# Splitting the first weights between two tiles, with idle products on TensorE and a later decode of the down weights

### What is the reference?

```python
# sparse MLP: the half of s that is smallest in magnitude is set to zero in each row
s = silu(ln(x) @ w_gate.T)          # w_gate, w_up 1376 x 512
s[topk(-abs(s), 688)] = 0
x = x + (s * (ln(x) @ w_up.T)) @ w_down.T
# quantized FFN: 4-bit codes, zero points and scales by groups of 128 rows, inner size 1792
x = x + (silu(ln(x) @ deq(gate)) * (ln(x) @ deq(up))) @ deq(down)
x = x + attention(ln(x))            # 32 heads of 16, 2 sequences of 512
x = x + ffn(ln(x))                  # the same FFN again
```

### What was edited?

At the opening ScalarE and VectorE treat weight slabs and tiles 0 and 1 in turn. TensorE transposes tile 1 in the middle of the projection of tile 0. It also runs 40 products of the identity with itself into a bank that nobody reads: 12 when the identity is there, 20 when x has landed, 8 behind the first transposes. In the first FFN chunk one chunk of down weights is decoded in each of all 14 blocks (`LATE`), and 14 chunks ahead of it.

```diff
--- before.py
+++ after.py
@@ -77,7 +77,7 @@
     SG = HB * FB
     N_GU = 2 * HB * QC
     N_D = FB * (H // CW)
-    LATE = FB - 4
+    LATE = FB
     HD1 = HD + 1
     DOWN_PARTS = ((P, slice(0, 3)), (P, slice(3, 6)), (P, slice(6, 9)), (P, slice(9, AB - 1)), (AR, slice(AB - 1, AB)))
     DP = len(DOWN_PARTS)
@@ -667,12 +667,20 @@
                     act.activation(scratch16[:, j, :], v_abs[n % 2][:, j, :], ACT.Sign, scale=-1.0, bias=cur[:, j:j + 1],
                                    accum_out=signs[:, j:j + 1]).then_inc(cut_counted, 1)
 
-            for t in range(2):
-                fill_x(t)
-            for loaded, stage, dst in ((wg_loaded, gate_stage, ga), (wu_loaded, up_stage, ua)):
-                for hb in range(HB):
-                    act.wait_ge(loaded[hb], 16)
-                    act.activation(dst[0][:, hb, :], stage[:, hb, :], ACT.Copy, scale=WS).then_inc(wa_hi, 1)
+            def weight_high(m, hb):
+                loaded, stage, dst = ((wg_loaded, gate_stage, ga), (wu_loaded, up_stage, ua))[m]
+                act.wait_ge(loaded[hb], 16)
+                act.activation(dst[0][:, hb, :], stage[:, hb, :], ACT.Copy, scale=WS).then_inc(wa_hi, 1)
+
+            weight_high(0, 0)
+            weight_high(0, 1)
+            fill_x(0)
+            weight_high(0, 2)
+            weight_high(0, 3)
+            weight_high(1, 0)
+            fill_x(1)
+            for hb in range(1, HB):
+                weight_high(1, hb)
             def down_part(i):
 
                 if i == 0:
@@ -901,14 +909,22 @@
                 w = min(4, AB - 4 * g)
                 fill([q[:, 4 * g:4 * g + w, :] for q in ha_t], w * P, bank)
 
-            for t in range(2):
-                normed(t)
-                fill_x(t)
-            for i, (stage, dst) in enumerate(((gate_stage, ga), (up_stage, ua))):
-                for hb in range(HB):
-                    dve.wait_ge(wa_hi, HB * i + hb + 1)
-                    dve.scalar_tensor_tensor(dst[1][:, hb, :], stage[:, hb, :], WS, dst[0][:, hb, :],
-                                             ALU.mult, ALU.subtract).then_inc(wa_lo, 1)
+            def weight_low(m, hb):
+                stage, dst = ((gate_stage, ga), (up_stage, ua))[m]
+                dve.wait_ge(wa_hi, HB * m + hb + 1)
+                dve.scalar_tensor_tensor(dst[1][:, hb, :], stage[:, hb, :], WS, dst[0][:, hb, :],
+                                         ALU.mult, ALU.subtract).then_inc(wa_lo, 1)
+
+            normed(0)
+            weight_low(0, 0)
+            fill_x(0)
+            weight_low(0, 1)
+            normed(1)
+            weight_low(0, 2)
+            weight_low(0, 3)
+            fill_x(1)
+            for hb in range(HB):
+                weight_low(1, hb)
             def start(n):
                 dve.wait_ge(ga_abs, 2 * n + 2)
                 dve.tensor_scalar(cur[:, :], sums[:, n, :], GUESS / IA, None, ALU.mult).then_inc(cut_ready, 1)
@@ -1482,11 +1498,26 @@
                     part(g, out1)
                 rows(GB)
 
+            ident16 = ident[:, :].bitcast(F16)
+
+            def keep_busy(n):
+
+                for _ in range(n):
+                    pe.matmul(ps[:, DO, 0:2 * P], ident16[:, 0:P], ident16, start=True, stop=True)
+
             pe.wait_ge(const_ready, 1)
-            for t in range(2):
-                normed(t)
+            keep_busy(12)
+            pe.wait_ge(x_loaded[0], 16)
+            keep_busy(20)
+            normed(0)
+            keep_busy(8)
             pe.wait_ge(tr_lo, 1)
-            project(ga, 0, 0).then_inc(ga_full, 1)
+
+            def second_tile(hb):
+                if hb == 1:
+                    normed(1)
+
+            project(ga, 0, 0, second_tile).then_inc(ga_full, 1)
             pe.wait_ge(tr_lo, 2)
             project(ga, 3, 1).then_inc(ga_full, 1)
             pe.wait_ge(ga_silu, 1)
```

### Where does the old version spend its time?

How to read it: one execution, slowest core, us unless ns; L and a number is a source line. 1 busy time by engine, 2 the same in 40 slices (tenths; PEclk the granted TensorE clock), 3 DMA queues, 4 the chain that set the end, 5 groups by cost and what they waited for, 6 DMA issues and landing times.

```text
span 849.4 us, 11733 instructions
## 1 busy us (share of the span) xinstructions
PE 790.0 (93%) x4033; PEld 326.0 (38%) x4033; DVE 691.4 (81%) x1201; ACT 429.5 (51%) x588; POOL 441.5 (52%) x648
## 2 busy tenths in 40 slices
PE   3999999988999979999999999998999899999997
PEld 1554555543334534444433211111123344444443
DVE  5888655858999768898957699999998789878875
ACT  4795647366334224443202488786773544444442
POOL 0388878986663106856673966953902221223211
PEclk9999999999999989999999999999999999999999
DMA  9845544343210050000180102313533000000001
GB/s 364 248 136 155 167 131 120 102 123 71 62 43 1 1 222 1 0 1 1 30 115 5 32 21 56 65 34 41 57 27 30 1 1 0 1 26 25 0 1 50
DMA packets 49337, 54.54 MB, mean 64 GB/s; under 512 B 11660, under 2 KB 40316, under 8 KB 49276
## 3 DMA queue, kind: packets, MB, share of 16 engines
q1 hardware_dynamic: 41980, 47.86, 20.9%
q0 software_dynamic: 7296, 5.91, 4.4%
HBM read 41.02 MB, written 2.10 MB: 51 GB/s over the span
## 4 chain that ended last, share of the span: by engine, by line
PE 58%; DVE 27%; ACT 6%; issue 4%; POOL 4%; DMA 0%; DVEq 0%; ACTq 0%
PE ps L1559 16%; DVE work L1324 13%; PE ps L1423 11%; PE ps L1425 11%; PE ps L1424 11%; ACT work L667 3%; PE ps L1721 2%; PE ps L1694 2%; DVE wa L1164 2%; DVE wa L1175 2%; DVE wa L910 1%; PE ps L1432 1%; POOL work L542 1%; POOL wa L563 1%; PE ps L1506 1%
## 5 line engine op out<-in xcount | busy, mean ns | idle before, releaser
L1559 PE MATMUL ps<-work,wf 128*128 128x512 f16 x896 | 233.2, 384 | 10.8 <-ACT wa L748 3.9
L542 POOL TENSOR_TENSOR work<-work 128x512 f16<-128x512 f32 x56 | 64.9, 1160 | 223.5 <-ACT work L757 223.5
L1324 DVE TENSOR_REDUCE work<-ps 128x1 f16<-128x512 f32 x256 | 159.4, 683 | 9.6 <-PE ps L1694 9.3
L810 ACT ACTIVATE wa<-ps 128x1024 f32<-128x1024 f32 x128 | 126.6, 1025 | 49.5 <-PE ps L1707 49.4
L1164 DVE SCALAR_TENSOR_TENSOR wa<-ps,work,wa 128x512 f32<-128x512 f32 x168 | 125.2, 745 | 23.4 <-PE ps L1559 16.5
L1175 DVE SCALAR_TENSOR_TENSOR wa<-ps,work,wa 128x512 f32<-128x512 f32 x168 | 125.4, 746 | 14.6 <-PE ps L1559 7.7
L1559 PEld LDWEIGHTS ps<-work,wf 128*128 128x128 f16 x896 | 85.6, 99 | 126.1 <-ACT wa L748 8.9
L748 ACT ACTIVATE wa<-ps,work 128x512 f32<-128x512 f32 x112 | 76.1, 680 | 100.0 <-PE ps L1559 100.0
L1423 PE MATMUL ps<-wa,work 128*128 128x512 f16 (+1 forms) x328 | 121.0, 369 | 4.8 <-DVE wa L910 3.6
L1424 PE MATMUL ps<-wa,work 128*128 128x512 f16 (+1 forms) x328 | 120.8, 368 | 0.0
L1425 PE MATMUL ps<-wa,work 128*128 128x512 f16 (+1 forms) x328 | 120.7, 368 | 0.0
(11 more groups left out here) (151 smaller groups left out, 1182.3 us busy)
## 6 DMA issues: line engine op xcount, KB each, us to landing
work<-in_gate_z SPq DMA_DIRECT2D x28, 128.0 KB, 2.9
work<-in_gate_w SPq DMA_DIRECT2D x28, 128.0 KB, 3.0
work<-in_up_z SPq DMA_DIRECT2D x28, 128.0 KB, 2.8
work<-in_up_w SPq DMA_DIRECT2D x28, 128.0 KB, 2.9
work<-in_down_z SPq DMA_DIRECT2D x28, 128.0 KB, 3.0
work<-in_down_w SPq DMA_DIRECT2D x28, 128.0 KB, 2.2
work<-in_down_s SPq DMA_DIRECT2D x28, 128.0 KB, 3.0
work<-in_qkvw SPq DMA_DIRECT2D x1, 3072.0 KB, 10.4
```

What stands on the lines that cost most here:

```text
L542: pool.tensor_tensor(h_t[b][1], h_f[b], h_t[b][0], ALU.subtract).then_inc(hf_lo, 1)
L810: act.activation(probs[kb % PB][:, t % 2, :, :], ps[:, 3 + t % 2 * 2:5 + t % 2 * 2, :], ACT.Exp, scale=HD ** -0.5).then_inc(exp_done, 1)
L1324: dve.tensor_reduce(maxima[:, p % 2, at:at + 1], ps[:, r % 3, :], AX, ALU.max).then_inc(max_done, 1)
L1559: mm = pe.matmul(ps[:, bank, :], w[:, g, ib * P:(ib + 1) * P], x_in[part][:, g, :], start=part == 0, stop=part == 1)
```

### What were the times without the change?

| what | value |
|---|---|
| median of 3 runs | 852.93 us (851.91 to 853.64) |
| the profiled execution: its time, its span | 851.32 us, 849.4 us |
| busy: PE, DVE, ACT, POOL | 93%, 81%, 51%, 52% of the span |
| chain that ended last: PE, DVE, ACT, issue, POOL | 58%, 27%, 6%, 4%, 4% |
| PE busy in 0 to 15, 15 to 20, 20 to 60 us | 2.20, 3.11, 40.00 us |
| PE busy in 60 to 80, 80 to 100, 100 to 150 us | 18.58, 20.00, 49.94 us |
| four up slabs, 688 KB each: median from issue to landing | 11.5 us, issued from 3.24 to 5.2 us |
| POOL decode of one down chunk near 190 us | 3.24 us from one start to the next |

### What happened to the run time?

Run time stayed within half a per cent, down by 0.49%.

| | before | after |
|---|---|---|
| median of 5 runs | 851.91 us (851.32 to 853.64) | 848.23 us (847.84 to 848.42) |
| ratio, 95% interval | | 0.9951 [0.994, 0.9961] |
| span of the profiled execution | 849.4 us | 846.6 us |
| VectorE ends the low halves of the slabs | 27.26 us | 22.55 us |
| VectorE has the first cut (`cur`) | starts at 35.94 us | starts at 30.78 us |

What follows compares the result with a forecast made beforehand. The prediction took VectorE, splitting weights, then TensorE, waiting for it, to bound the opening. Sum: 852.93 - 4.1 (VectorE's gain) + 0.1 (last decode) = 848.9 us, 8 times in 10 between 846.8 and 851.3.

Steps and rivals of the forecast that it cites:

- a sum of 4.1 us saved and 0.1 us lost: Whole kernel: about 4.1 us gained by VectorE at the opening; 0.1 us added, with the last decode possibly costing 0 to 0.5 us.
- VectorE bounds the opening, and its idle 1.90 + 1.84 + 0.55 us are filled: Opening: low halves fill VectorE's idle stretches, so it leaves the last one about 4.3 us earlier, less new waits, at 23.1 us.
- Some 0.2 us of new waits: Opening: new waits of VectorE take some 0.2 us off the 4.3 us from its filled idle stretches.
- TensorE's lead is not kept, as it waits for VectorE's pruned tile near 79 us, already for 0.6 us before: TensorE starts projecting 5.7 us earlier, but waits for VectorE near 79 us, so the path gains only VectorE's 4.1 us.
- What follows shifts along: After the wait near 79 us TensorE is busy without a break until 150 us, and later work shifts by the gain.
- Four chunks fewer ahead let the gain pass: Before GpSimd's first FFN subtraction, slack 3.82 us: four decodes fewer give 13 us, no gain alone, letting 4.1 us pass.
- Decodes in the last four blocks hold up each subtraction: First FFN chunk: VectorE slows these decodes, each subtraction waits over a microsecond, about 854.8 us; slower by over 0.2%: 0.06.

### Why was the prediction right?

The main cause of the measured outcome, 851.91 to 848.23 us: at the opening VectorE no longer idles while tiles 0 and 1 go through TensorE and ScalarE, and ends the weight halves 4.71 us earlier, and GpSimd has four decodes fewer ahead of the first FFN chunk, so that it is ready when that chunk comes early. Both are needed. The new opening with 18 instead of 14 chunks decoded ahead took 852.02 us, ratio 0.9996 to the kernel before, because TensorE stood 4.8 us waiting for GpSimd's first subtraction, which makes the low half of the hidden block; the later decodes alone took 852.23 us, ratio 0.9998. The new opening and the later decodes without the idle products, beside those two on one chip, took 848.23 us, ratio 0.9955 [0.9941, 0.997]: the idle products are not the main cause. The new orders on ScalarE, VectorE and TensorE were only run together; that VectorE's is the one that counts is read from the traces.

Point by point:

- The forecast was 848.9 us by a sum of 4.1 us saved and 0.1 us lost, from 852.93 us; the kernel before then had a median of 851.91 us over five runs, so the forecast saving was 4.0 us and the measured one 3.7 us. The last down products of the first FFN chunk did start 284.55 - 280.38 = 4.17 us earlier. That this agrees so closely with 4.1 us is partly luck: it is a larger gain, 5.16 us at the first cut, less 1.0 us lost on the way, and the forecast had neither in that size.
- "VectorE bounds the opening, and its idle 1.90 + 1.84 + 0.55 us are filled": right. It ended the low halves of the weights at 22.55 us, forecast 23.1, and the first product of a projection started at 11.05 us, forecast 11.2.
- "Some 0.2 us of new waits": mis-sized. VectorE waited 1.11 us for the other six tiles of x, which land behind the gate and up weights, and here 1.6 us later than in the kernel before. That this did not cost more was a term which the forecast did not have: from the statistics to the first cut VectorE needed 7.11 us instead of 8.76, since GpSimd's decodes no longer fall on its small operations. The two nearly cancel, 1.20 us against 1.65 us, and the first cut (`cur`) came 5.16 us earlier.
- "TensorE's lead is not kept, as it waits for VectorE's pruned tile near 79 us, already for 0.6 us before": right in the outcome, with the wrong meeting. The 0.6 us were waited at 75.18 us. The lead went earlier: TensorE stood 2.0 us for a product of VectorE near 62 us, and the granted clock then fell to 0.56 and 0.59 for 4 us. The transposes of the pruned tile came 4.4 us earlier, and the next ones, which start when VectorE has its low halves, 5.2 us.
- "What follows shifts along": right in the main. The shift was 5.08 us at the first subtraction of the FFN and 4.17 us at the last down products. Of the 0.91 us between them, 0.42 us lie in one FFN block (from the fifth subtraction to the sixth 7.80 instead of 7.38 us). They are no cost of the change: all seven other profiles have 7.80 or 7.81 us there, also those with the old opening, and the profile of the kernel before stands alone. The other 0.49 us come with the decodes in the last blocks. From the tenth subtraction to the last down products the four profiles with 14 decodes in the blocks took 23.40 to 23.71 us, the four with 12 or 10 of them 23.14 or 23.15 us. So they cost 0.3 to 0.6 us; the forecast had 0 to 0.5 us and put 0.1 us into the sum.
- "Four chunks fewer ahead let the gain pass": right, and undersized. From 3.82 us of slack and 4.1 us of shift only 0.3 us would have been lost without them. In fact the whole gain was lost. The slack had been read from one profile: GpSimd ended 18 chunks at 197.16 us there, but at 199.64 us in the kernel with idle products alone and at 200.13 us with the new opening. With 16 chunks ahead it had 2.50 us to spare, and the ratio was 0.9917 beside 0.9924 for the changed kernel.
- "Decodes in the last four blocks hold up each subtraction", the strongest way to a slower kernel: it did not happen. GpSimd still waited 1.29 to 1.61 us for ScalarE ahead of each of the last four.

The idle products did what they are for and it hardly counted. Without them the first product of the projection took 0.61 us instead of 0.39, VectorE waited 1.84 us for the transposes of tile 1 and the first cut came 1.38 us later; at the last down products 1.2 us were left of that. Part of what they give they take back: in the five kernels with idle products the other six tiles of x landed 18.1 to 18.4 us after they were issued, in the three without 16.8 to 17.1 us. Why is not known. The times do not settle what they are worth in the changed kernel: 848.23 us with and without them, but on different occasions, with ratios of 0.9951 and 0.9924 with them and 0.9955 without. Alone in the old order, with 28 more of them, they gave a ratio of 0.9991 [0.998, 1.0003].

What stays open: the size of the gain. The changed kernel had ratio 0.9951 [0.994, 0.9961] in one comparison and 0.9924 [0.9911, 0.9938] in another, with the kernel before at 851.91 and 853.93 us, so 3.7 and 6.5 us; the traces show 4.2 us at the end of the first FFN chunk. One part of the scatter is the granted clock in the attention stage, 0.83 or 0.91 from 580 to 600 us in two profiles of the same kernel, which moved the rest of the kernel by 1.4 us. What decides which of the two comes was not found.

### What carries over to other kernels?

When two engines are both early, the gain is that of the one on whose results the other next waits; look for the next meeting before counting the surplus. Before moving a start earlier, list every engine that must be ready at the later meeting, and how long each was idle there: the slack of 3.82 us of a helper engine was as binding as the work on the path. Read such a slack from more than one profile: the same 18 decodes ended at 197.16, 199.64 and 200.13 us in three kernels. An idle stretch at a serial hand-over (normalize, transpose, split) is best filled with independent work of the same engine that is needed anyway.

### What did the runs show of the hardware?

VectorE's small operations in SBUF can take four times as long beside GpSimd: in the kernel before an operation on 128x6 elements took 0.66 or 0.67 us instead of 0.17 and ended within 0.03 us of GpSimd's running operation. It goes the other way too. Timeline of the kernel before, near 202 us:

```profile
202.14 2.14 DVE L932 SCALAR_TENSOR_TENSOR work<-work,cur 128x1376 f32<-128x1376 f32 x1
...
202.92 1.63 POOL L527 TENSOR_SCALAR work<-work 128x256 f32<-128x256 int32 x1
```

VectorE's mask takes 1.63 us elsewhere (at 58.72 us) and starts here beside a running operation of GpSimd; GpSimd's next one takes 1.63 us instead of 0.41 and ends 0.27 us behind the mask. The Trainium skill, page "SBUF — State Buffer", section "SBUF: two separate sides", calls the port pair that the two engines share an exclusive lock, held for the whole instruction, not a split of bandwidth. The pairs of end times agree with that.

TensorE's clock fell behind short waits, though not each time. In the changed kernel, after 2.01 us without a product, at 63.88 us, the products took 0.63 us instead of 0.38 from the third on, until 67.4 us. After 2.50 us at the same place, in its second profile, the granted clock fell too, but after 2.16 us, in the kernel with 18 chunks ahead, it stayed 1.00: the length of the wait alone does not decide. In a stretch of the attention stage with waits of 0.68, 1.02 and 1.24 us the granted clock fell as well. At the opening the identity products brought it up: the first four transposes took 0.65 us instead of 1.09 us without them, and the first projection, 0.57 us behind the last of them, started at 0.39 us a product instead of 0.61. The Trainium skill, page "TensorE: Matmul & The Clock Gate", section "What's actually happening", says that the throttled state is the default and that activity releases it. The products at the opening agree.
